# Filling 7.2 MB of record slots during the first attention instead of among the first loads of a decoder layer

## The chip, the core and the metric

The kernel runs on one core of one Trainium2 chip. The metric is device microseconds of one execution. TensorE (PE) multiplies, VectorE (DVE), ScalarE (ACT) and GpSimd (POOL) do the elementwise work, and SyncE (SP) issues the transfers.

## What is computed

One decoder layer over 128 sequences of 64 tokens with 128 features in fp32, in three residual parts:

```python
x = x + self_attention(layernorm(x), ...)       # 16 heads of 8, causal, score minus distance
x = x + cross_attention(kv=ctx, q=layernorm(x), mask, ...)
x = x + ffn(layernorm(x), Wg, W1, W2)           # 8 experts of 128 -> 256 -> 128
```

In the cross attention the call is `xattn(kv=ctx_1024, q=layernorm(x), mask, ...)`: the queries come from x, keys and values from `ctx_1024`, and a bias of distance and parity is added. In the feed-forward part each expert takes the `T // E` tokens with the highest probability; a token belongs to the likeliest of the experts that took it (to its likeliest expert if none did), and its result is scaled by that probability.

## The kernel before

The 8192 tokens are 64 tiles of 128, held in `x_all` for the whole run; 4 tiles are a block, so there are 16 blocks. `attention` runs the self attention over blocks 0 to 15 and then the cross attention over the same blocks, as one software pipeline; `feed_forward` follows.

**The pipeline's order.** Each engine has one program, written by hand with semaphores. `schedule` gives each the same shape: a body of two blocks written out for blocks 0 and 1, a hardware loop over the bodies in the middle of the first attention, one or two written-out bodies at its end, and the same again for the second attention. A body has four steps, two per block (`h` is 0 or 1). In step `h == 0` of block b TensorE projects q and k of block b+1, VectorE executes `normalise(b + 2)` at L698, whose last instruction increments `s_ln`, and in step `h == 1` come the values' projection, `statistics(b + 3)` and the transposition of x for block b+2. Each step has on TensorE 32 matmul passes of scores (L452), 2 times 8 passes of transposition (L465) and 2 times 64 of values (L478); an fp32 matmul shows as two passes, a transposition as one, each with a weight load. At the end of the first body VectorE also executes `cross_tables` (L704 to L731), small tables for the second attention.

**SP's program** (L325 to L378) in order: the first block of x, constants, weights, small tables, the rest of x (3 MB in the last transfer), the weights of the cross attention, the rest of the constants; then the fill (L349 to L351); then, after `s_split` from `cross_tables`, six small transfers of `bt`; then the loop of `load(c, par)`, which brings a block's part of `ctx` and mask for the second attention. The first two are free to start at once, the others wait for progress of the second attention. Then the experts' weights, and at the end SP waits for `s_we`, `s_cst2` and `s_slots`.

**The fill.** The feed-forward part sorts the tokens that are not treated densely by expert: it writes records of 258 numbers (token, normalised token, its number, its gate) to the DRAM tensor `slots`, at places computed from the routing, and reads them back in order. There are 56 tiles of 128 slots, 7.2 MB, and some stay unused. So all slots are filled first with an empty record, whose token number is out of range: one transfer from `empty`, a single record per partition that GpSimd sets at the start (`s_empty` reaches 2), repeated 56 times. `s_slots` marks its landing.

Of the kernel before, what the change touches and what calls it, by code (L numbers as in the profile page):

```python
# [15 lines left out]
P = 128  # L16
# [16 lines left out]
R_NORM, R_TOKEN, R_GATE, REC = D, 2 * D, 2 * D + 1, 2 * D + 2  # L33
# [3 lines left out]
ROUTED = -(-(PLACED + EXPERTS - 1) // 8) * 8  # L37
# [57 lines left out]
def after(engine, semaphore, value):  # L95

    if isinstance(value, int) and value <= 0:
        return
    engine.wait_ge(semaphore, value)


def passed(engine, semaphore):

    engine.sem_inc(semaphore, 1)
# [26 lines left out]
def attention(nc, a, x_all, cst, w1, w2, s_we, empty, stat3, rstd3):  # L131
    ctx = ExitStack()
    with ctx:
# [6 lines left out]
        def sem(name):  # L140
            return ctx.enter_context(nc.semaphore(name))
# [74 lines left out]
        s_empty = sem("s_empty")  # L216
        s_slots = sem("s_slots")
# [19 lines left out]
        s_ln = sem("s_ln")  # L237
# [86 lines left out]
        @block.sync  # L324
        def _(sp):  # L325
            def load_x(i):
                b0, b1 = X_CHUNKS[i]
                sp.dma_start(x_all[:, b0 * BLOCK:b1 * BLOCK, :], x_dram[:, b0 * BLOCK:b1 * BLOCK, :]).then_inc(s_x[i], 16)

            load_x(0)  # L330
            sp.dma_start(cst[:, 0:C_SAME], a["cst"][:, 0:C_SAME]).then_inc(s_cst, 16)
            sp.dma_start(w_in[:, 0, :, :], a["w_self"]).then_inc(s_w[0], 16)
            load_x(1)
            sp.dma_start(b_col[:, :], a["b_col"]).then_inc(s_bcol, 16)

            sp.dma_start(scal[:, :], a["scalars"].rearrange("(o c) -> o c", o=1).to_broadcast([P, 3])).then_inc(s_small, 16)
            sp.dma_start(w_sym[:, :, :], a["w_sym"]).then_inc(s_small, 16)
            sp.dma_start(sym_in[:, :], a["L0_xattn_Wsym"].rearrange("o d -> d o")).then_inc(s_small, 16)
            sp.dma_start(tab[:, 0, :], a["biases"]).then_inc(s_small, 16)
            sp.dma_start(rows32[:, :], a["rows"]).then_inc(s_small, 16)  # L340
            for att in range(2):
                sp.dma_start(b_out[:, att, :],
                             a["biases"][4 * att + 3:4 * att + 4, :].to_broadcast([P, D])).then_inc(s_bin, 16)
            load_x(2)
            load_x(3)
            sp.dma_start(w_in[:, 1, :, :], a["w_cross"]).then_inc(s_w[1], 16)
            sp.dma_start(cst[:, C_SAME:C_COLS], a["cst"][:, C_SAME:C_COLS]).then_inc(s_cst2, 16)

            sp.wait_ge(s_empty, 2)  # L349
            sp.dma_start(a["slots"].rearrange("(n p) r -> p n r", p=P),  # L350
                         empty[:, :].unsqueeze(1).to_broadcast([P, ROUTED, REC])).then_inc(s_slots, 16)  # L351

            sp.wait_ge(s_split, 5)
            for c in range(2):
                for part in range(3):
                    sp.dma_start(bt[c * 3 + part:c * 3 + part + 1, :, :], split[:, c, part, :]).then_inc(s_bt, 16)

            def load(c, par):
                after(sp, s_cT, c - 1)
                sp.dma_start(ctx_in[par][:, :, :], ctx_dram[:, bass.ds(c * BLOCK, BLOCK), :]).then_inc(s_ctx[par], 16)  # L360
                after(sp, s_mf, c - 1)
                passed(sp, s_passed_s)
                sp.dma_start(mask_in[par][:, :, :], mask_dram[:, bass.ds(c * BLOCK, BLOCK), :]).then_inc(s_mask[par], 16)

            for c in range(2):
                load(c, c)
            with sp.Fori(1, BLOCKS // 2) as i:
                for par in range(2):
                    load(i * 2 + par, par)

            for e in range(EXPERTS):
                sp.dma_start(w1[:, e * (FF // P):(e + 1) * (FF // P), :].rearrange("p c f -> p (c f)"),
                             a["L0_ffn_W1"][e]).then_inc(s_we, 16)
                sp.dma_start(w2[:, e * (FF // P):(e + 1) * (FF // P), :],
                             a["L0_ffn_W2"][e].rearrange("(c f) d -> f c d", f=P)).then_inc(s_we, 16)
            sp.wait_ge(s_we, 2 * 16 * EXPERTS)
            sp.wait_ge(s_cst2, 16)
            sp.wait_ge(s_slots, 16)  # L378
# [1361 lines left out]
```

## Time and profile before

| | |
|---|---|
| median of 3 runs | 814.8 us (814.49 to 817.77) |
| the profiled execution | 816.31 us |
| its span | 814.2 us |
| mean granted TensorE clock | 0.957 |
| busy in the span: PE, DVE, POOL, ACT | 86%, 79%, 66%, 64% |
| DMA over the span | 39.17 MB, 48 GB/s |

The profiled execution's own time is 2.1 us above its span, which is counted from the first to the last instruction in the trace. All numbers of stretches are taken from this execution.

### The profile page before, as it was taken

The page shows a single profiled execution, that of the slowest core. Times are in us where ns is not written, and L with a number is a line of the kernel's source. Part 1 is how long each engine was busy: PE and PEld are TensorE (multiplying, and loading weights), DVE is VectorE, ACT ScalarE, POOL GpSimd, SP SyncE. Part 2 cuts the span into 40 slices and gives each one's busy share as a digit, 9 for nine tenths or more (in the row PEclk, how much of TensorE's full clock was granted, in tenths as well). Part 3 has the DMA queues.
Part 4 walks back from the last instruction along what each step waited for, and adds up shares of the span by engine and source line. Part 5 has one row for each costly group of instructions (what it writes and reads, how often), then busy time and mean ns, then how long its engine had stood idle before and what let it go on. Part 6 is the DMA issues. An engine that isn't in the chain of part 4 may idle for free. (4 is left out here: it accounts for less than half of the span.)

```text
span 814.2 us, 33677 instructions
## 1 busy us (share of the span) xinstructions
PE 702.3 (86%) x13537; PEld 525.0 (64%) x13537; DVE 643.7 (79%) x1671; ACT 521.1 (64%) x1037; POOL 539.6 (66%) x534
## 2 busy tenths in 40 slices
PE   7879999999998888988999899877899889969880
PEld 3656676776676666766667667654466566759870
DVE  6778898898898778989999998887699798337650
ACT  4555787787787776778778777852465356526540
POOL 5747787887887877887888788843100057727773
PEclk9798999999999999999999999997999989979995
DMA  8941000000000100001000003000000023346530
GB/s 226 315 123 33 2 0 0 0 0 0 0 0 3 31 19 18 17 15 28 14 16 14 19 23 105 2 3 1 0 2 0 1 85 118 118 136 177 151 91 15
DMA packets 46981, 39.17 MB, mean 48 GB/s; under 512 B 12506, under 2 KB 42660, under 8 KB 46908
## 3 DMA queue, kind: packets, MB, share of 16 engines
q1 hardware_dynamic: 42812, 28.69, 13.1%
q0 software_dynamic: 4096, 9.50, 3.4%
q8 instruction: 47, 0.77, 0.4%
q14 instruction: 26, 0.21, 0.1%
HBM read 20.22 MB, written 18.46 MB: 48 GB/s over the span
## 5 line engine op out<-in xcount | busy, mean ns | idle before, releaser
L900 POOL TENSOR_TENSOR logit<-logit,top 128x1024 f32<-128x1024 f32 x128 | 243.6, 1903 | 36.7 <-DVE top L744 36.6
L623 ACT ACTIVATE probT<-probT_ps 128x512 f32<-128x512 f32 x256 | 139.2, 595 | 88.7 <-PE probT_ps L465 87.8
L744 DVE TENSOR_REDUCE top<-logit 128x16 f32<-128x1024 f32 x128 | 155.9, 1218 | 3.3
L465 PE MATMUL probT_ps<-cst,logit 128*128 128x128 f32 x1024 | 140.7, 281 | 9.8 <-ACT logit L618 8.7
L465 PEld LDWEIGHTS probT_ps<-cst,logit 128*128 128x128 f32 x1024 | 112.0, 142 | 44.0 <-issue 35.8
L618 ACT ACTIVATE logit<-logit 128x1024 f32<-128x1024 f32 x128 | 135.8, 1061 | 1.2 <-POOL logit L900 1.2
L478 PEld LDWEIGHTS out_ps<-v_bd,probT 128*32 128x32 f32 x8192 | 84.0, 111 | 64.5 <-issue 47.5
L478 PE MATMUL out_ps<-v_bd,probT 128*32 128x18 f32 x8192 | 97.4, 188 | 20.9 <-ACT probT L623 8.5
L1150 POOL DMA_INDIRECT slots<-record,place_i x48 | 46.6, 971 | 93.7 <-DVE record L1470 79.4
L870 POOL TENSOR_SCALAR k_bd<-k_sb,cst 128x512 f32<-128x512 f32 x128 | 86.6, 695 | 3.9 <-ACT k_sb L591 1.7
L452 PE MATMUL score_ps<-k_bd,q_sb 32*64 32x256 f32 x2048 | 77.3, 396 | 10.7 <-issue 6.7
L739 DVE TENSOR_TENSOR logit<-score_ps,cst 128x1024 f32<-128x1024 f32 x64 | 77.7, 1215 | 9.1 <-PE score_ps L452 9.0
L889 POOL TENSOR_TENSOR x_all<-x_all,b_out 128x512 f32 (+1 forms) x32 | 40.7, 1272 | 60.5 <-DVE xn L698 60.5
L739 DVE TENSOR_TENSOR logit<-score_ps,mbias 128x1024 f32<-128x1024 f32 x64 | 77.6, 1212 | 3.1 <-PE score_ps L452 2.1
L1587 POOL DMA_INDIRECT out<-dense_y x56 | 55.5, 991 | 27.5 <-DVE dense_y L1691 13.5
L1261 PEld LDWEIGHTS logit_ps<-w,dense_hT 128*128 128x128 f32 x512 | 63.5, 195 | 15.1 <-issue 13.0
L412 PE MATMUL front_ps<-xT,w_in 128*128 128x512 f32 x94 | 53.2, 649 | 16.3 <-ACT cT L576 13.0
L1246 PE MATMUL xT_ps<-dense_xT,w 128*128 128x512 f32 x128 | 64.7, 623 | 2.7 <-ACT dense_hT L1187 2.7
L1261 PE MATMUL logit_ps<-w,dense_hT 128*128 128x128 f32 x512 | 64.9, 280 | 1.1 <-DVE x_all L1484 1.1
L452 PEld LDWEIGHTS score_ps<-k_bd,q_sb 32*64 32x64 f32 x2048 | 45.6, 133 | 18.9 <-issue 13.1
L1187 ACT ACTIVATE dense_hT<-xT_ps 128x512 f32<-128x512 f32 x64 | 37.1, 593 | 23.1 <-PE xT_ps L1246 22.9
L748 DVE RECIPROCAL rden<-out_ps 128x32 f32<-128x32 f32 x64 | 22.9, 358 | 35.8 <-PE out_ps L478 35.7
(220 smaller groups left out, 1214.6 us busy)
## 6 DMA issues: line engine op xcount, KB each, us to landing
slots<-empty SPq DMA_DIRECT2D x1, 7224.0 KB, 31.8
dense_y<-slots SPq DMA_DIRECT2D x56, 129.0 KB
ctx_in<-in_ctx SPq DMA_DIRECT2D x16, 256.0 KB, 2.8
w<-in_L_ffn_W SPq DMA_DIRECT2D x16, 128.0 KB, 2.7
out<-x_all SPq DMA_DIRECT2D x4, 256.0 KB, 2.8
out<-dense_y POOLq DMA_INDIRECT x56, 2.6
cst<-in_cst SPq DMA_DIRECT2D x1, 852.0 KB, 6.7
slots<-record,place_i POOLq DMA_INDIRECT x48, 2.7
```

Of the source, the lines that this page charges most:

```text
L452: mm = pe.matmul(score_ps[64 * s:64 * s + 64, g, t, :, :], q_sb[par][CG * g:CG * g + CG, 2 * h + t, 64 * s:64 * s + 64], k_bd[par][CG * g: ...
L465: mm = pe.transpose(probT_ps[:, m, :], logit[2 * w + t][:, 2 * m:2 * m + 2, :], ident)
L478: mm = pe.matmul(o_ps[CG * g:CG * g + CG, t, m, :], probT[t][:, m, CG * g:CG * g + CG], v_bd[par][:, 2 * (2 * h + t) + g // 2, m], start=T ...
L618: act.activation(logit[2 * w + t][:, :, :], logit[2 * w + t][:, :, :], ACT.Exp).then_inc(s_prob, 1)
L623: act.activation(probT[t][:, 4 * half:4 * half + 4, :], probT_ps[:, 4 * half:4 * half + 4, :], ACT.Copy).then_inc(s_pTe, 1)
L739: dve.tensor_tensor(logit[2 * w + t][:, :, :].rearrange("p (g h) k -> p g h k", g=4), score_ps[:, :, t, :, :], bias.unsqueeze(1).unsqueeze ...
L744: dve.tensor_reduce(top[2 * w + t][:, :], logit[2 * w + t][:, :, :], AX.X, ALU.max).then_inc(s_top, 1)
L870: ins = pool.tensor_scalar(k_bd[par][:, :, h, :], k_sb[:, :].rearrange("p (t k) -> p t k", k=SEQ), cst[:, C_HEAD + h:C_HEAD + h + 1], 1.0, ...
L900: pool.tensor_tensor(logit[2 * w + t][:, :, :], logit[2 * w + t][:, :, :], top[2 * w + t][:, :].unsqueeze(2).to_broadcast([P, HEADS, SEQ]) ...
L1246: pe.matmul(xT_ps[c][:, :, :].rearrange("p t c -> p (t c)"), w1[:, e * (FF // P) + c, :], dense_xT[:, q * BLOCK:q * BLOCK + BLOCK, :].rear ...
L1261: mm = pe.matmul(logit_ps[g % 2][:, t, :], dense_hT[g % 2][:, c, t * P:t * P + P], w2[:, e * (FF // P) + c, :], start=(c == 0), stop=(c == ...
L1587: pool.indirect_dma_start(a["out"], bass.IndirectOffsetOnAxis(ap=record[:, n % HELD, R_TOKEN:R_TOKEN + 1].bitcast(U32), axis=0), res[:, n ...
```

## The change

SP issues the same transfer with the same waits later in its program: behind the `bt` transfers and the first two loads of `ctx` and mask, and with one more wait, for `s_ln` to reach 6, that is for the end of the sixth normalisation on VectorE (block 5's). Nothing else differs.

```diff
-            sp.wait_ge(s_empty, 2)
-            sp.dma_start(a["slots"].rearrange("(n p) r -> p n r", p=P),
-                         empty[:, :].unsqueeze(1).to_broadcast([P, ROUTED, REC])).then_inc(s_slots, 16)
-
             sp.wait_ge(s_split, 5)
...
+            FILL_AT = 6
             for c in range(2):
                 load(c, c)
+            sp.wait_ge(s_ln, FILL_AT)
+            sp.wait_ge(s_empty, 2)
+            sp.dma_start(a["slots"].rearrange("(n p) r -> p n r", p=P),
+                         empty[:, :].unsqueeze(1).to_broadcast([P, ROUTED, REC])).then_inc(s_slots, 16)
+
             with sp.Fori(1, BLOCKS // 2) as i:
```

## Rows read from the trace of the kernel before

**Rows 1.** The page, part 2: GB/s of DMA in 40 slices of 20.36 us
```profile
GB/s 226 315 123 33 2 0 0 0 0 0 0 0 3 31 19 18 17 15 28 14 16 14 19 23 105 2 3 1 0 2 0 1 85 118 118 136 177 151 91 15
```

**Rows 2.** SP's timeline: start, duration, transfer issued
```profile
19.32 0.43 SPq L350 DMA_DIRECT2D slots<-empty  x1
56.76 4.21 SPq L356 DMA_DIRECT2D bt<-split  x6
61.02 0.44 SPq L360 DMA_DIRECT2D ctx_in<-in_ctx  x1
```

**Rows 3.** The page, part 6: KB, us from issue to landing
```profile
slots<-empty SPq DMA_DIRECT2D x1, 7224.0 KB, 31.8
```

**Rows 4.** VectorE's timeline, the normalisations of blocks 3 to 7
```profile
32.57 1.13 DVE L698 SCALAR_TENSOR_TENSOR xn<-x_all,mv,rstd 128x128 f32<-128x128 f32 x4
...
59.11 1.13 DVE L698 SCALAR_TENSOR_TENSOR xn<-x_all,mv,rstd 128x128 f32<-128x128 f32 x4
...
76.89 1.13 DVE L698 SCALAR_TENSOR_TENSOR xn<-x_all,mv,rstd 128x128 f32<-128x128 f32 x4
...
93.63 1.13 DVE L698 SCALAR_TENSOR_TENSOR xn<-x_all,mv,rstd 128x128 f32<-128x128 f32 x4
...
108.98 1.13 DVE L698 SCALAR_TENSOR_TENSOR xn<-x_all,mv,rstd 128x128 f32<-128x128 f32 x4
```

**Rows 5.** Stretch, busy us of PE, PEld, DVE, ACT, POOL, granted clock, DMA share, GB/s
```profile
58.00:62.00 4.00, 0.89 (x20) 0.68 (x21) 4.00 (x8) 1.18 (x3) 1.44 (x2) 0.90 0.02 5
62.00:68.00 6.00, 5.98 (x162) 3.65 (x157) 3.83 (x11) 1.63 (x2) 5.42 (x5) 0.50 0.46 104
...
95.00:245.00 150.00, 139.85 (x3770) 105.56 (x3776) 135.29 (x255) 116.84 (x207) 125.43 (x110) 1.00 0.00 0
```

**Rows 6.** VectorE's timeline, first and last of the 15 rows of cross_tables
```profile
54.28 0.41 DVE L705 CAST rows<-rows 6x512 bf16<-6x512 f32 x1
...
57.74 0.20 DVE L731 TENSOR_SCALAR xbias<-xb 128x64 f32<-128x64 f32 x1
```

**Rows 7.** TensorE's timeline under the fill; in brackets idle before, and its releaser
```profile
29.50 0.74 PE L478 MATMUL out_ps<-v_bd,probT 128*32 128x18 f32 x64 [0.36 <-ACT probT L623]
...
35.34 0.37 PE L478 MATMUL out_ps<-v_bd,probT 128*32 128x18 f32 x21
37.49 0.83 PE L478 MATMUL out_ps<-v_bd,probT 128*32 128x18 f32 x43 [1.79 <-issue]
38.25 2.07 PE L412 MATMUL front_ps<-xT,w_in 128*128 128x512 f32 x2
...
41.12 1.04 PE L452 MATMUL score_ps<-k_bd,q_sb 32*64 32x256 f32 x18
43.95 1.09 PE L452 MATMUL score_ps<-k_bd,q_sb 32*64 32x256 f32 x14 [1.78 <-issue]
...
52.87 0.62 PE L478 MATMUL out_ps<-v_bd,probT 128*32 128x18 f32 x50 [1.09 <-issue]
```

**Rows 8.** TensorE's timeline, from 79.7 to 85 us
```profile
79.73 0.80 PE L478 MATMUL out_ps<-v_bd,probT 128*32 128x18 f32 x64
80.46 1.13 PE L412 MATMUL front_ps<-xT,w_in 128*128 128x512 f32 x2
...
82.33 0.65 PE L452 MATMUL score_ps<-k_bd,q_sb 32*64 32x256 f32 x5
83.77 1.11 PE L452 MATMUL score_ps<-k_bd,q_sb 32*64 32x256 f32 x27 [0.79 <-issue]
```

**Rows 9.** DMA queues from 78 to 92 us: packets, MB, share of 16 engines
```profile
q8 instruction: 3, 0.05, 1.6%
```

**Rows 10.** TensorE's timeline, first and last of four groups after an idle stretch
```profile
61.84 1.10 PE L478 MATMUL out_ps<-v_bd,probT 128*32 128x18 f32 x64 [3.11 <-DVE x_all L757]
...
65.95 2.17 PE L452 MATMUL score_ps<-k_bd,q_sb 32*64 32x256 f32 x32
```

**Rows 11.** DMA queues from 36 to 41 us
```profile
q1 hardware_dynamic: 1620, 1.67, 109.6%
```

## The prediction

> **What bounds the kernel now.** I read the slices of the page first, for traffic [rows 1]: the first four, to about 81 us, hold it, and then there is hardly any for eight slices. SP's timeline [rows 2] and the DMA issues [rows 3] say what that traffic is: the fill of the slots, 7.2 MB, issued at 19.3 us, landed 31.8 us later, at about 51. Then I took the pace of the first attention from one instruction that VectorE executes once a block, the normalisation at L698 [rows 4]. From 93.6 to 109.0 us a block takes 15.35 us; that is the undisturbed pace, with no DMA and a full clock from 95 to 245 us [rows 5]. From 32.6 to 59.1 us a block takes 26.54, from 59.1 to 76.9 it takes 17.78, and the next takes 16.74. So the fill can have cost only what is in the first of these: 26.54 - 15.35 = 11.2 us. Of that, 3.7 us are `cross_tables`, which VectorE runs once, from 54.28 to 57.94 [rows 6]; they stay. 7.5 us are left.
>
> TensorE's rows show these 7.5 us [rows 7]. It stops three times with the releaser "issue", for 1.79, 1.78 and 1.09 us, and after the first two the same kind of matmul takes twice as long: the projection of 2 passes takes 2.07 us at 38.25, and 1.13 at 80.46 [rows 8]. Count the matmuls between stops: 43 + 2 + 64 + 18 = 127 from 37.49, and 126 from 43.95 to the third stop. With their weight loads these are some 254 instructions each time. The DMA view has packets of a queue of kind "instruction", of 16 KB [rows 9]. I read the stops as TensorE waiting for its next 16 KB block of code, which it asks for as it enters the block before.
>
> That gives a latency for each fetch, counting 127 matmuls back from a stop. The block missing at 35.7 was asked for at 29.7 (49 of the 64 matmuls of the row at 29.50, then 77 more) and TensorE resumed at 37.5: 7.8 us. The next was asked for at 37.5 and came at 44.0: 6.5. The third: 44.0 to 52.9, 8.9. Mean 7.7, all while the fill held the DMA engines. For one without it: the stop before 83.77 lasts only 0.79 us [rows 8]; 126 matmuls back is 79.8, so 4.0 us. The fill makes a block of code 3.7 us later (2.5 to 4.9).
>
> **The change, part by part.** Removed: SP's wait on `s_empty` and its fill between the constants and `bt`. SP itself costs nothing: the next thing it waits for is `s_split`, which came at 56.8 [rows 2]. What it gives back is the three stops and the slow clock behind two of them, 7.5 us, less what code fetching costs without a fill. Undisturbed, the block after the one asked for at 35.7 comes at 39.7, and TensorE reaches it after 127 matmuls, at about 38.8 (a run of 43, the projection at 1.1, 64 more, 18 scores: 3.1 us). So a stop of 0.9 stays, like the one of 0.79 at 83.0, whose block interval is 16.74, 1.4 above the pace [rows 4]. Gain: 7.5 - 1.4 = 6.1 us. Bounds: 7.5 if that stop vanishes, 4.7 if two such stay.
>
> Moved ahead: the six `bt` transfers and the four loads of `ctx` and mask are issued at the same events as before, and nothing uses them until the second attention. Behind the new wait on SP stand only the fill and the loads of the loop, whose first is issued at 263 us. The end of the fill is waited for at the block's end, hundreds of us after it lands, about 105. All this is nothing.
>
> Added: the fill itself, once `s_ln` is 6, the end of the sixth normalisation, 78.0 us on the clock of before [rows 4]. The question is what TensorE is doing then. Its loop over two blocks began when block 2 did (the projection in front of the normalisation at 59.1), so at 78 it is half through the **first pass**, and that pass's code still arrives: three 16 KB packets lie between 78 and 92 us, and none can be among the traffic of zero from 95 to 245, so later passes fetch nothing [rows 5, 9]. The fill thus meets fetches again. The two that matter, on the clock of before:
>
> The block asked for at 79.8, 1.8 us after the fill is issued. It comes not 4.0 but 7.7 us later, at 87.5, not 83.8: the stop grows from 0.8 to 4.5 us, +3.7 (2.5 to 4.9; 0 if the fetch slips in ahead of the fill's queue). TensorE will then be at the low clock: after the idle 3.11 us at 58.7, four groups of 61.84 to 68.12 take 1.10, 2.07, 1.06 and 2.17 us with a granted 0.50 [rows 5, 10], and at full clock 0.74, 1.13, 0.74 and some 1.1 [rows 7, 8]: 2.7 us more. I take 2.7, as the stop is longer than either 1.8 or 3.11; the lower bound is 1.0, the one projection at 38.25.
>
> The block asked for on resuming. Its 126 matmuls took from 83.8 to about 90.5, 6.7 us; with the low clock 9.4, more than 7.7, so it adds nothing. If the first fetch slipped through, this one costs 7.7 - 6.7 = 1.0, and 1.0 of clock: 2.0.
>
> Cost: 3.7 + 2.7 = 6.4 us (2.0 to 7.6). VectorE cannot hide it: it waits for each group's scores and values, and TensorE is busy 139.85 of 150 us [rows 5]. The other engines fetch rarely, and their code is asked for long ahead at tens of instructions a block; nothing.
>
> How long can a fetch be held back? From 36 to 41 us 1,620 packets took 109.6% of 16 engines [rows 11], 54 ns each. The Trainium skill ("DMA: Bandwidth & Descriptors", Queues, rings and completion order) says that a DMA engine alternates between its queues packet by packet, a packet being up to 64 descriptors. As an estimate that is at most 64 x 54 ns = 3.5 us of extra wait, near the 3.7 read off the stops; the sum would be 0.2 us better by it.
>
> **Sum.** Profiled execution 816.3 (span 814.2), -6.1 + 6.4 = 816.6. It is 1.5 above the median of the runs, 814.8, so in their terms 815.1. Under 4.1 us (0.5%) the measurement hardly tells from no change.
>
> **Rivals.** (a) *The fill misses the fetch at 79.8*, and only the next is late: cost 2.0, time 814.8 - 6.1 + 2.0 = 810.7. For it: only 1.8 us lie between issue and request. Against: `ctx_in` was issued at 61.0 and the DMA share is 0.46 from 62 us on, 0.02 before [rows 2, 5], so the fill is under way by then. Chance 0.20.
> (b) *Slower: the branch back waits for a fetch in flight.* At about 90.5 TensorE asks for the code behind the loop, and 106 matmuls, 3.1 us, later it branches back. Before, the code landed in about that time. Under the fill it lands 7.7 after the request, 4.6 after the branch is due. If a branch waits for that, the time is 815.1 + 4.6 = 819.7; it decides as soon as the fetch outlasts those 3.1 us. Nothing in the trace shows such a wait. Chance 0.13.
> (c) *Both are inert*: the stops are not the fill's, and the fill costs nothing at either place: 814.8. Against it speak the latencies, 6.5 to 8.9 with and 4.0 without. The Trainium skill ("Runtime: NRT & Kernel Launch", Instruction fetch mechanics) says that crossing a 16 KB boundary of code is mostly hidden, which is this rival; the stops of rows 7 and 8 disagree. Chance 0.10.
> My forecast, a loss that takes the place of the gain: 0.57.
>
> **The numbers.** Faster by over 0.5% is (a) whole, with a little of the forecast's spread (cost 2.5 of its lower bounds, gain up to 7.5): 0.21. Slower is (b) and gain 4.7 against cost 7.6 and more: 0.16. The rest, 0.63. Range 809.5 to 819.5: its lower end takes (a) with a gain of 7.3, its upper end most of the way to (b); 0.2 is left outside.
>
> **What would show it.** Right: the L698 interval that was 26.5 is about 20.4; no stop over 1.2 us for "issue" from 25 to 55 us; the clock full from 35 on until the stop at `cross_tables`. The fill issued at 72; then a stop of TensorE of 4 to 5 us near 77 to 82 on the new clock, a stretch at 0.50 behind it, and the interval that was 16.74 now 22 to 24. From 110 us on everything earlier or later by one constant. Wrong: no long stop after 72 (a), or one at the loop's end near 88 (b), or the old stops still there (c).

## The result and the profile after

| | before | changed |
|---|---|---|
| median of 20 runs each | 815.74 us | 813.55 us |
| lowest to highest | 814.40 to 817.99 | 811.01 to 817.11 |
| ratio, with its 95% interval | | 0.9974 (0.9964 to 0.9984) |
| span of the profiled execution | 814.2 us | 809.6 us |

The kernel became 2.1 us faster, 0.26%: small, but clear of the interval. I had forecast 0.3 us slower. The time is in the range; the sign is not the one I gave. The change moves the line numbers of everything behind it by 2, so that L698 of before is L700 (in experiments that add a line it can be another).

The pace first: VectorE's timeline of the changed kernel, the normalisations of blocks 2 to 7, which answer to [rows 4].

```profile
17.40 1.13 DVE L700 SCALAR_TENSOR_TENSOR xn<-x_all,mv,rstd 128x128 f32<-128x128 f32 x4
...
31.32 1.55 DVE L700 SCALAR_TENSOR_TENSOR xn<-x_all,mv,rstd 128x128 f32<-128x128 f32 x4
...
51.81 1.13 DVE L700 SCALAR_TENSOR_TENSOR xn<-x_all,mv,rstd 128x128 f32<-128x128 f32 x4
...
69.27 1.13 DVE L700 SCALAR_TENSOR_TENSOR xn<-x_all,mv,rstd 128x128 f32<-128x128 f32 x4
...
90.76 1.13 DVE L700 SCALAR_TENSOR_TENSOR xn<-x_all,mv,rstd 128x128 f32<-128x128 f32 x4
...
106.14 1.13 DVE L700 SCALAR_TENSOR_TENSOR xn<-x_all,mv,rstd 128x128 f32<-128x128 f32 x4
```

| interval between normalisations | before | changed |
|---|---|---|
| blocks 2 to 3 | 15.17 | 13.92 |
| blocks 3 to 4 | 26.54 | 20.49 |
| blocks 4 to 5 | 17.78 | 17.46 |
| blocks 5 to 6 | 16.74 | 21.49 |
| blocks 6 to 7 | 15.35 | 15.38 |

6.05 us came back in the second line and 4.75 us went in the fourth. The first line, 1.25 us, I had not forecast. Behind block 6 both keep one pace: the ten intervals that follow take 153.35 and 153.20 us together.

Now SP's timeline and TensorE's of the changed kernel. The columns are start, duration, engine, line, operation, tiles, shapes, count, and in brackets the idle time in front of it with its releaser.

```profile
19.11 0.43 SPq L347 DMA_DIRECT2D cst<-in_cst  x1
49.46 4.21 SPq L352 DMA_DIRECT2D bt<-split  x6
53.71 0.44 SPq L356 DMA_DIRECT2D ctx_in<-in_ctx  x1
...
70.43 0.37 SPq L366 DMA_DIRECT2D slots<-empty  x1
```

```profile
35.16 1.12 PE L414 MATMUL front_ps<-xT,w_in 128*128 128x512 f32 x2
36.21 0.74 PE L480 MATMUL out_ps<-v_bd,probT 128*32 128x18 f32 x64
36.92 1.87 PE L454 MATMUL score_ps<-k_bd,q_sb 32*64 32x256 f32 x32
...
45.58 0.62 PE L480 MATMUL out_ps<-v_bd,probT 128*32 128x18 f32 x50 [0.88 <-issue]
...
72.11 0.81 PE L480 MATMUL out_ps<-v_bd,probT 128*32 128x18 f32 x64
72.85 1.12 PE L414 MATMUL front_ps<-xT,w_in 128*128 128x512 f32 x2
73.91 0.74 PE L480 MATMUL out_ps<-v_bd,probT 128*32 128x18 f32 x64
74.72 0.65 PE L454 MATMUL score_ps<-k_bd,q_sb 32*64 32x256 f32 x5
79.17 2.00 PE L454 MATMUL score_ps<-k_bd,q_sb 32*64 32x256 f32 x27 [3.81 <-issue]
81.10 1.97 PE L467 MATMUL probT_ps<-cst,logit 128*128 128x128 f32 x8
82.86 0.64 PE L489 MATMUL out_ps<-cst,o_sb 128*128 128x128 f32 x2
83.28 1.24 PE L438 MATMUL front_ps<-w_in,xT 128*128 128x128 f32 x8
```

The rows answer to [rows 7] and [rows 8]. Of the three stops, the first is gone, the second is only seen as a row of 32 scores that takes 1.87 us instead of 1.12, and the third is 0.88 instead of 1.09. The projection takes 1.12 us and not 2.07, and the block of code that follows the one entered at about 38 us comes at 45.58. Then the fill is issued at 70.43, and at the same place in the stream as the stop of 0.79 us before, after 5 of 32 scores, TensorE stops for 3.81 us. Behind it the scores and transpositions run at half speed, and the stretch from 79 to 85 us has a granted clock of 0.61. The first row below is the stretch from 20 to 26 us, at 1.00; in the kernel before it was granted 0.52, and the 1.25 us of the first line lie there (columns as in [rows 5]); whether the fill has to do with that clock is taken up with the runs below.

```profile
20.00:26.00 6.00, 3.47 (x51) 2.85 (x52) 5.75 (x13) 4.08 (x7) 5.51 (x5) 1.00 0.74 257
79.00:85.00 6.00, 5.80 (x49) 4.63 (x48) 2.44 (x2) 2.50 (x5) 1.21 (x2) 0.61 1.05 277
```

### The profile page after: what moved, and what is told of

Same layout as the page of the kernel before. It is cut to its first block and busy times, and to the rows that moved or that the text cites. A ratio compares the mean times of both kernels' runs of the same rounds, so it can differ in the third digit from the quotient of the medians.

```text
span 809.6 us, 33678 instructions
## 1 busy us (share of the span) xinstructions
PE 694.2 (86%) x13537; PEld 519.7 (64%) x13537; DVE 644.2 (80%) x1671; ACT 521.1 (64%) x1037; POOL 539.8 (67%) x534
## 5 line engine op out<-in xcount | busy, mean ns | idle before, releaser
L480 PEld LDWEIGHTS out_ps<-v_bd,probT 128*32 128x32 f32 x8192 | 83.7, 111 | 61.1 <-issue 43.4
L1248 PE MATMUL xT_ps<-dense_xT,w 128*128 128x512 f32 x128 | 62.0, 601 | 4.6 <-ACT dense_hT L1189 4.6
L454 PEld LDWEIGHTS score_ps<-k_bd,q_sb 32*64 32x64 f32 x2048 | 45.4, 133 | 20.5 <-issue 14.6
L495 PEld LDWEIGHTS out_ps<-w_in,oT 128*128 128x128 f32 x256 | 35.2, 193 | 23.5 <-ACT oT L630 14.7
## 6 DMA issues: line engine op xcount, KB each, us to landing
slots<-empty SPq DMA_DIRECT2D x1, 7224.0 KB, 28.8
```

Source lines behind the costliest of these rows:

```text
L454: mm = pe.matmul(score_ps[64 * s:64 * s + 64, g, t, :, :], q_sb[par][CG * g:CG * g + CG, 2 * h + t, 64 * s:64 * s + 64], k_bd[par][CG * g: ...
L480: mm = pe.matmul(o_ps[CG * g:CG * g + CG, t, m, :], probT[t][:, m, CG * g:CG * g + CG], v_bd[par][:, 2 * (2 * h + t) + g // 2, m], start=T ...
L1248: pe.matmul(xT_ps[c][:, :, :].rearrange("p t c -> p (t c)"), w1[:, e * (FF // P) + c, :], dense_xT[:, q * BLOCK:q * BLOCK + BLOCK, :].rear ...
```

## The experiments

Each was timed beside the kernel before on the same chip; the ratios are to it. The medians of different groups are not to be compared, only the ratios: four groups of runs gave 814.8, 816.0, 814.8 and 813.9 us for the kernel before.

### The fill behind the eighth and the seventh normalisation

```diff
-            FILL_AT = 6
+            FILL_AT = 8      # and 7 in the other
```

> The fill waits for the eighth normalisation, which lies in the second pass of TensorE's loop. If the fill costs only by making blocks of code late, this one costs nothing: TensorE stops for about 0.8 us near 75 us instead of 3.8, stays at the full clock, the interval of the normalisations that took 21.5 us takes some 16.7, and the kernel gains a further 4.8 us over the changed one: about 7 us under the kernel before, ratio 0.991 to 0.992. If instead the long stop near 75 us is not the fill's, it stays where it is and the time equals that of the changed kernel, ratio 0.997. If the fill costs by its traffic wherever it lies, a stop or a longer interval appears from 100 to 130 us, and the time again equals that of the changed kernel.

Measured: 0.9937 (0.9919 to 0.9954). The interval of 21.49 us is 16.20. TensorE's timeline with the fill at the eighth, at the place of the long stop, and the stretches before, at and under the fill (issued at 102.4 us):

```profile
75.09 0.65 PE L454 MATMUL score_ps<-k_bd,q_sb 32*64 32x256 f32 x5
76.00 1.11 PE L454 MATMUL score_ps<-k_bd,q_sb 32*64 32x256 f32 x27 [0.26 <-issue]
77.04 1.09 PE L467 MATMUL probT_ps<-cst,logit 128*128 128x128 f32 x8
```

```profile
70.00:85.00 15.00, 13.75 (x374) 10.00 (x373) 12.83 (x26) 10.96 (x20) 12.72 (x11) 1.00 0.01 4
102.00:131.00 29.00, 26.95 (x753) 20.60 (x753) 25.95 (x50) 22.41 (x39) 24.81 (x22) 1.00 0.87 255
```

The stop is 0.26 us. From 102 to 131 us the same 7.2 MB cross with the clock at 1.00 and no stop of over 0.2 us, and the block intervals there are 15.30 and 15.38 us. So the traffic costs nothing in itself, and the long stop was the fill's. The cost of meeting the first pass of the loop is 21.49 - 16.20 = 5.3 us.

The DMA view also says where the late fetch lost its time. Blocks of code travel as 16 KB packets of the queue q8, and each of the long stops shown in this document ends 1.3 to 1.5 us after such a packet has landed. Counting 126 passes back from the stop, TensorE entered the block before at 72.3 us in the changed kernel and at 72.6 with the fill at the eighth. The first two rows are of the changed kernel from 72.26 to 76.9 us, the third of the same kernel from 76.9 to 77.9, the last of the fill at the eighth from 73.4 to 74.5 (packets, MB, share of 16 engines; the packet of q14 is half as large, and one comes near this place in both kernels):

```profile
q1 hardware_dynamic: 1485, 1.53, 105.6%
q14 instruction: 1, 0.01, 0.4%
...
q8 instruction: 1, 0.02, 5.8%
...
q8 instruction: 1, 0.02, 5.6%
```

The packet started 4.7 us after the block before was entered, against 0.9 us without the fill, and then took 0.93 us, against 0.99. The whole delay lies ahead of the packet, not in its travelling.

> The fill waits for the seventh normalisation, about 84 us, at the start of the second pass, when one block of code, the one behind the loop, has been asked for or is in flight and the branch back lies behind TensorE. If only code that is executed next matters, this is as good as waiting for the eighth: 7 us under the kernel before, ratio 0.991 to 0.992. If a fetch in flight can hold up the loop, it is slower than with the eighth by 2 us or more.

Measured: 0.9926 (0.9908 to 0.9943), as good as the eighth. The fill was issued at 87.3 us, and the interval under it took 15.35 us. The branch back at the end of the first pass lay at 84.7 us, ahead of the fill, so this run does not show what a fetch in flight does to a branch. The changed kernel does, with the loop's branch on TensorE (from 80 to 130 us: shortest, median and longest in ns, first and last start):

```profile
L298 PEldq COMPARE_BRANCH  x2: 212/230/247, 89.4 to 120.0; - x2
```

At 89.4 us the fill was under way, and the block of code behind the loop, asked for at about 87.0, was still out: its packet started at 91.8. TensorE began the next transpositions at 89.45, and the interval from 90.76 to 106.14 us is 15.38. So no fetch in flight held the branch up.

### Both kernels once more

> The changed kernel once more, beside the others on one chip. Ratio 0.997 (0.995 to 0.999). Its profile says whether what I had not forecast in its first trace belongs to the kernel: the full clock from 20 to 26 us and the interval of 13.9 us between the normalisations of blocks 2 and 3, where the kernel before had 0.52 and 15.2 us. If the early fill caused that slow clock, the clock is full here again; if it comes and goes by itself, it may be low here.

Measured: 0.9992 (0.9974 to 1.0009); the first result, 0.9974, lies at the end of this interval. The profile repeats the first one: intervals of 13.94, 20.73, 17.30, 21.48 and 15.36 us, a stop of 3.81 us at 79.25.

> The kernel before against itself: ratio 1.000 within 0.001, which shows what such a comparison can tell. Its profile is a second look at the stretch from 20 to 26 us. If the early fill causes the slow clock there, it is at about 0.5 again and the interval from block 2 to block 3 takes 15.2 us; if not, it may be at 1.0 with 13.9 us. The three stops between 35 and 53 us, and the interval of some 26.5 us, should be there again either way.

Measured: 0.9993 (0.9977 to 1.0010). Its three stops are 0.91, 3.15 and 1.67 us and not 1.79, 1.78 and 1.09, but the interval is 26.74. The intervals from block 3 to block 7 add up to 76.41 and 75.67 us in the two profiles of the kernel before, and to 74.82 and 74.87 in those of the changed one: 1.2 us in favour of the change. The stretch from 20 to 26 us is not settled by the fill: the granted clock there was 0.52, 0.72 and 0.72 in the profiles with a fill among the first loads (the kernel before twice, and the half fill below), but 1.00, 1.00, 0.77, 1.00, 0.72, 1.00, 1.00 and 0.72 in the eight without one that start in the same way. Where it is below 1.00, the interval from block 2 to block 3 is 14.6 to 15.2 us, else 13.9 to 14.0. It also falls with no fill near, so how much of this 1.25 us of the first trace is the change's, if any, is open.

### Earlier, and in the second attention

```diff
-            FILL_AT = 6
+            FILL_AT = 5      # and 17 in the other
```

> The fill waits for the fifth normalisation, about 53 us, when TensorE has just begun the first pass of its loop, so that four or five blocks of code arrive under it instead of two. Code theory: blocks of code come 6.5 to 9 us after they are asked for; TensorE used up the last blocks of the pass in 4.4, 7.0, 6.1 and 2.8 us, so there are three or four stops with 8 to 11 us in all and the low clock behind them: 12 to 15 us over the kernels that fill at the seventh or eighth, about 6 us over the kernel before, ratio 1.004 to 1.010. Rival, that a fill costs the same few us wherever it lies in the first attention: the time of the changed kernel, ratio 0.998.

Measured: 1.0026 (1.0010 to 1.0041). Slower than the kernel before, but not by what I expected: two long stops, not three or four. TensorE's timeline with the fill at the fifth, issued at 56.7 us:

```profile
70.51 1.04 PE L480 MATMUL out_ps<-v_bd,probT 128*32 128x18 f32 x58 [4.04 <-issue]
...
85.16 1.11 PE L454 MATMUL score_ps<-k_bd,q_sb 32*64 32x256 f32 x27 [3.55 <-issue]
```

The intervals from block 4 to 5 and 5 to 6 are 22.43 and 21.32 us, against 17.63 and 16.20 with the fill at the eighth: 4.8 and 5.1 us. A long stop costs about 5 us each time. That there are only two shows that not every late block is reached early enough for TensorE to stop. My count took every block of code to be used up as fast as in the kernel before; I did not work out which of them stop it.

> The fill waits for the 17th normalisation, about 240 us, where the second attention begins with bodies that are written out and a loop whose code is all new. Code theory: the blocks of code are asked for there some 3.9, 5.5 and 7.9 us apart, so of four or five fetches under the fill three stop TensorE, for 3.8, 2.2 and 3.8 us, and the clock falls: 8 to 15 us over the fill at the eighth, ratio to the kernel before 1.002 to 1.011. Nothing changes before 240 us: block 7 is normalised at about 101 us as with the fill at the eighth. Rival, that only the start of the kernel is sensitive: the time of the fill at the eighth, ratio 0.993.

Measured: 1.0011 (0.9996 to 1.0027), 0.7% above the fill at the eighth, some 6 us. That is a little under what I expected (1.002 to 1.011), and the profile has one long stop instead of three:

```profile
247.92 2.01 PE L454 MATMUL score_ps<-k_bd,q_sb 32*64 32x256 f32 x32 [4.29 <-issue]
249.86 1.97 PE L467 MATMUL probT_ps<-cst,logit 128*128 128x128 f32 x8
```

The interval around it is 21.45 us (16.26 with the fill at the eighth) and the next 18.50 (17.29). So the first attention is nothing special: where code is new at the start of the second, the fill costs the same.

### Half of the fill early

The lines are against the kernel before.

```diff
+            sp.dma_start(a["slots"]...[:, 0:28, :], empty...)    # old place
...
+            sp.wait_ge(s_ln, 8)
+            sp.dma_start(a["slots"]...[:, 28:56, :], empty...)
...
-            sp.wait_ge(s_slots, 16)
+            sp.wait_ge(s_slots, 32)
```

> The first 28 of the 56 rows of slots are filled at the old place, the rest behind the eighth normalisation. The early half occupies the DMA engines to about 37 us, so it meets the block of code asked for at 28.5 to 30 us and hardly the one after, and none after that. Code theory: the first of the three stops stays (1 to 2 us), the second shrinks to below 1, the interval of 26.5 us becomes 21 to 23.5, and the kernel lies 1 to 3 us above the fill at the eighth, ratio 0.993 to 0.996. If a fill costs by its bytes, the interval is halfway, 23.5, with all three stops at half their length.

Measured: 0.9927 (0.9911 to 0.9942), no slower than the fill at the eighth. The interval from block 3 to 4 is 21.52 us, 0.9 more than there, with stops of 0.42, 0.69 and 1.15 us (I had expected 1 to 2 us for the first). So the cost does not go by bytes: the first half of the fill took about a sixth of the 6 us, the second half the rest. I had expected this kernel 1 to 3 us above the fill at the eighth; it is 1 in the profile and none in the times.

### Longer pieces

```diff
-        empty = sb("empty", [P, REC])
+        empty = sb("empty", [P, 4, REC])
...
-            sp.dma_start(a["slots"].rearrange("(n p) r -> p n r", p=P),
-                         empty[:, :].unsqueeze(1).to_broadcast([P, ROUTED, REC])).then_inc(s_slots, 16)
+            sp.dma_start(a["slots"].rearrange("(n p k) r -> p n (k r)", p=P, k=4),
+                         empty[:, :, :].rearrange("p k r -> p (k r)").unsqueeze(1).to_broadcast([P, ROUTED // 4, 4 * REC])).then_inc(s_slots, 16)
```

> The change as it is, but the source holds four empty records per partition, so that each contiguous piece is 4128 bytes instead of 1032, a quarter as many. It tells what the block of code waits for. If it waits behind a fixed number of pieces, each now four times as long, the stop of 3.8 us near 75 us grows to 8 us or more, and the kernel is slower than the changed one by 4 to 10 us, ratio 1.002 to 1.010. If it waits behind a fixed amount of bytes or time, the stop stays at 3 to 5 us, ratio 0.997. If pieces this long are cut again, nothing changes either; the number of packets in the DMA view says so.

Measured: 0.9986 (0.9974 to 0.9998). TensorE's row and the DMA queues from 72 to 90 us, first of this kernel, then of the changed one:

```profile
78.93 1.18 PE L454 MATMUL score_ps<-k_bd,q_sb 32*64 32x256 f32 x27 [3.82 <-issue]
```

```profile
q1 hardware_dynamic: 1694, 6.94, 98.1%
q8 instruction: 3, 0.05, 1.0%
```

```profile
q1 hardware_dynamic: 5195, 5.36, 107.1%
q8 instruction: 2, 0.03, 0.7%
```

1,694 packets moved 6.94 MB, so the pieces did travel whole, 4.1 KB each, four times as long; the fill landed in 21.7 us instead of 28.8. The stop is 3.82 us beside 3.81, and the packet of code started 4.7 us after the block before was entered in both. The block of code does not wait behind a fixed number of pieces.

### Other boundaries between the blocks of code

```diff
+            for i in range(16):
+                pe.matmul(score_ps[:, 0, 0, 0, 0:16], zero[:, 0:P], zero[:, 0:16], start=True, stop=True)
             pe.wait_ge(s_cst, 16)
```

> The change as it is, with 16 tiny matmuls more (32 passes and their 32 weight loads) among those that warm TensorE up, where it waits for x anyway. They do nothing but move every later boundary between blocks of code 32 passes ahead in the stream. Code theory: the block that stopped TensorE for 3.81 us at 75.4 was asked for at 72.2, under the fill issued at 70.4. Now it is asked for 32 passes earlier, at about 69, before the fill, comes after 4 us as usual, and is needed at about 74.3: the long stop is gone. The next is asked for at 74.3, comes 7 to 7.7 us later, at 81.3 to 82.0, and is needed at 81.0: a stop of 0.3 to 1 us, in the values' matmuls of the next step. The interval of 21.5 us becomes 16.5 to 18.5, and with the fill where the change put it the kernel gains 3 to 5 us over the changed one: ratio 0.992 to 0.994. Rival, that traffic as such or the scores' matmuls under it stop TensorE: the stop stays at the scores near 75 us and the ratio at 0.998.

> The same 32 passes with the fill behind the eighth normalisation, as a control for what they cost by themselves: no stop of TensorE over 1.2 us before 50 us, the first normalised blocks at the same times as before within 0.3 us, and the time of the fill at the eighth, ratio 0.991 to 0.994. By the code theory shift6 lies within 2 us of it; by the rival shift6 lies 4 to 5 us above it.

Measured: shift6 1.0222 (1.0197 to 1.0248), shift8 1.0052 (1.0031 to 1.0073). Both expectations of times failed. The control shows that the padding is dear by itself: the 32 passes take 3.64 us, the granted clock from 11 to 18 us is 0.53 instead of 1.00, and the normalisation of block 2 comes at 22.28 us instead of 17.41. The two ratios lie 0.017 apart, some 14 us (11 to 17), where I expected less than 2, and where the rival had 4 to 5. TensorE's timelines tell why; shift6 first:

```profile
78.33 0.52 PE L480 MATMUL out_ps<-v_bd,probT 128*32 128x18 f32 x39
83.48 0.39 PE L480 MATMUL out_ps<-v_bd,probT 128*32 128x18 f32 x25 [4.64 <-issue]
...
93.02 1.11 PE L454 MATMUL score_ps<-k_bd,q_sb 32*64 32x256 f32 x29
98.57 1.11 PE L454 MATMUL score_ps<-k_bd,q_sb 32*64 32x256 f32 x3 [4.44 <-issue]
```

```profile
80.32 0.52 PE L480 MATMUL out_ps<-v_bd,probT 128*32 128x18 f32 x39
81.56 0.40 PE L480 MATMUL out_ps<-v_bd,probT 128*32 128x18 f32 x25 [0.72 <-issue]
```

The stop sits after 39 of the 64 values' passes, where it sat after 5 scores: 25 + 5 = 30 passes with their loads, the load of the sixth score and the three semaphore and register instructions in between, are 64 instructions, exactly what was put in. So the stops lie at fixed distances in the stream of instructions, and traffic as such does not choose their place. That part of the code theory held. The stop did not get shorter, though. Counting 126 passes back, the control enters the block before at about 74.9 us and gets the next at 81.56: 6.7 us with no fill near (it is issued at 109). The packet of code started only at 79.4, 4.5 us after the block was entered, so a fetch does not start on entering a block in every case, as I had taken it to. In shift6 the same takes 10.5 us, and its packet started 8.2 us after. And there is a second long stop, of 4.44 us, at a boundary that lay behind the loop and was moved into it by the padding. The interval that holds both is 27.10 us, 16.98 in the control, and the next 17.06, 15.42 there: together 11.8 us, for two blocks of code late instead of one. The other 2 us or so of the two ratios' difference I cannot place.

### The fill 5 us later

```diff
             sp.wait_ge(s_ln, FILL_AT)
+            sp.wait_ge(s_pv, 6)
             sp.wait_ge(s_empty, 2)
```

> The change with one more wait ahead of the fill: for the values' matmuls of the sixth pair of tiles, which end at about 75 us, 4.6 us after the place of the change. By then the block of code that stopped TensorE for 3.81 us has landed or is about to (in the kernel that fills at the eighth TensorE resumed at 76.0). This is my rival (a) made by hand: only the next block, asked for at 76, is under the fill. It comes some 7 us later, at 83, and is needed at about 82: a stop of 1 us, 1 to 2 us of low clock at most. The interval that was 21.5 us becomes 17 to 19, and the kernel is 1 to 2.5 us slower than with the fill at the eighth and 3 to 4 us faster than the changed one: ratio 0.994 to 0.996. If the loss came from the traffic in this step and not from that one fetch, the interval stays above 20 and the ratio at 0.998.

Measured: 0.9931 (0.9914 to 0.9947), a little better than I expected and no worse than the fill at the eighth. The interval is 17.36 us, as expected. TensorE's timeline with this wait, the fill issued at 75.86:

```profile
75.84 0.65 PE L455 MATMUL score_ps<-k_bd,q_sb 32*64 32x256 f32 x5
77.28 1.11 PE L455 MATMUL score_ps<-k_bd,q_sb 32*64 32x256 f32 x27 [0.79 <-issue]
...
83.20 0.52 PE L401 MATMUL front_ps<-cst,xn 128*128 128x128 f32 x3
84.35 0.27 PE L401 MATMUL front_ps<-cst,xn 128*128 128x128 f32 x1 [0.63 <-issue]
```

The old stop is back to 0.79 us, and the next block of code is late by 0.63, in the middle of four transpositions. A shift of the fill by 5.4 us within the same step takes 4.1 us off the interval. The packet of code that is late in the changed kernel started at 75.0 here, before the fill was issued. What costs is that one fetch.

## Why the prediction was wrong

**What bounds the early blocks**: right in the main. Three blocks of code come late under the fill, and the interval from block 3 to block 4 shrank from 26.54 to 20.49 us, where I had written "about 20.4". The term of the gain, 6.1 us, measured 6.05. My sentence on what the gain is net of had one small error: a stop of 0.9 us was to stay near 38 us; it is some 0.7 there and 0.88 near 45. One thing I had put at nothing without a look: I said that the fill can have cost only what is in that interval, though it was issued at 19.3 us. The interval ahead of it is 1.25 us shorter in the changed kernel; as said above, it is open whether the fill is the reason.

**Moved ahead, at nothing**: right. `bt` and the first loads of `ctx` went out at 49 to 56 us, and the intervals behind block 6 are the same.

**Where the fill lands**: right. It was issued at 70.43 (forecast 72), in the first pass of the loop, and the later passes do not care, as the fills at the seventh and eighth show.

**The cost of the late block**: this is the term that failed, 6.4 us against 4.75 beside the kernel before (5.3 beside the fill at the eighth). Its two parts:

- The stop grew by 3.81 - 0.79 = 3.0 us, not 3.7. My 3.7 rested on three latencies, 7.8, 6.5 and 8.9 us, against 4.0. The third does not belong there. In the changed kernel, TensorE enters the same block at about 38 us, behind the 18th of the scores at 36.92, and the code after it comes at 45.58: 7.5 us, with no fill near. That block's fetch is late by itself (its packet started 5.0 us after the block before was entered, with a DMA share of 0.01 at most), and the fill added 1.4 to it, not 4.9. The first two alone have a mean of 7.15, 3.15 over 4.0. I had checked one block for its latency without a fill and taken it for all. Measured, the latency of the block that counts is 6.9 us under the fill, not 7.7; without one it is 3.9 in the kernel before and 3.4 with the fill at the eighth.
- The low clock: the four rows from 79.17 take 2.00 + 1.97 + 0.64 + 1.24 = 5.85 us against 1.11 + 1.09 + 0.38 + 1.06 = 3.64 behind the same place in the kernel before, at full clock: 2.2 us, not 2.7. A clock of 0.61 from 79 to 85 us means that its low part ended at about 83.7.
- Of the 5.2 us together VectorE's interval shows 4.75. What took up the other 0.5 us is not shown.

**The block asked for on resuming** adds nothing: right. No stop follows the long one.

**The sum**: with the measured cost it is 816.3 - 6.05 + 4.75 = 815.0, 1.3 us under before, and the two pairs of profiles give 1.2. The 20 runs have 2.1 us (1.3 to 2.9), a second comparison 0.7 (-0.7 to 2.1). What lies above 1.3 may be the clock from 20 to 26 us; that the early fill favours its fall is not shown, since three profiles with and eight without are too few.

**The sign** hung on 6.4 - 6.1 = 0.3 us, a difference of two terms whose bounds were each more than 1 us wide. With a cost 1.6 us smaller it turned. That the time fell into the range of 10 us says little for the sum.

**The rivals.** (a), the fill that misses the first fetch, did not happen, but the kernel with the wait for `s_pv` is that case: I gave it a cost of 2.0 us, and its interval of 17.36 us is 1.2 over that of the fill at the eighth and 0.6 over that of the kernel before. (b), a branch held up by a fetch in flight, is refuted by the changed kernel itself, whose branch at 89.4 us did not wait for the packet that started at 91.8. (c), both inert, is refuted by two opposite changes of 5 to 6 us.

**How long a fetch can be held back.** By the Trainium skill ("DMA: Bandwidth & Descriptors", Queues, rings and completion order) an engine alternates between queues by packets of up to 64 descriptors. I had read off it a wait of 3.5 us, for pieces of 54 ns. The measured 3.0 looked like it, but the pieces of 4,128 bytes took about 167 ns each (98.1% of 16 engines in 18 us, for 1,694 packets) and left the stop at 3.82 us, where 64 of them would take 10.7. So the agreement was chance. The wait is all ahead of the fetch's packet; what it is for stays open. The other rule, that crossing a boundary of code is mostly hidden ("Runtime: NRT & Kernel Launch" of the Trainium skill, Instruction fetch mechanics), would have made both places inert. The 0.26 us of the fill at the eighth agree with it; the 3.81 us with the fill, at the same place in the stream, disagree.

## What to carry to other kernels

A large transfer that nobody waits for can still cost, through code: it makes new blocks of instructions late, in straight-line code and in a loop's first pass, and costs nothing while engines run a loop whose code is resident. Put it behind the first pass; here one block later, at `s_ln` 7, made 0.3% of gain into 0.7%. And when a latency is read off several stops, take each against the same stop without the suspect, since each block of code has its own lead.

## What the runs showed of the hardware

- The block of TensorE's code that counts came 3.0 to 3.5 us later while other traffic filled the DMA engines (shares of 0.98 to 1.1), whether it moved in pieces of 1 or of 4 KB. Its packet started 4.7 us after the block before was entered instead of 0.9 to 1.1, took 0.93 us, and TensorE went on 1.3 us after it had landed.
- Each long stop that this made was 3.6 to 4.6 us. Where it was measured against the fill at the eighth it cost about 5 us with the low clock around it (0.61 over 6 us in the changed kernel): 4.8, 5.1, 5.3 and 5.2 us in four places, and 4.5 with the longer pieces (an interval of 20.74 us).
- Some blocks come late with next to no traffic: 7.5 and 6.7 us after their predecessors were entered, where another takes 4.0. There too the time is lost ahead of the packet, which started 5.0 and 4.5 us after. What decides this is open.
- The loop fetches nothing after its first pass (no traffic from 95 to 245 us in the kernel before). 3,770 passes in 150 us are 386 in a block, so with their loads some 1,540 instructions in the loop's two blocks. The Trainium skill ("Runtime: NRT & Kernel Launch", Instruction fetch mechanics) gives TensorE room for 2,048 instructions, and the trace agrees.
- A branch back to resident code did not wait for the block behind the loop: branch at 89.4 us, that block's packet at 91.8.
- 32 tiny matmul passes of 16 columns with their weight loads took 3.64 us where they were meant to hide in a wait.
